# Waiting for a store at gather 31 instead of gather 34, with the gathers before it landed

**Profiler page.** One profiled execution on the slowest core, in us unless ns is written; L12 is line 12 of the kernel. 1 busy time (PEld: TensorE's weight loads), 2 busy tenths in 40 slices (PEclk: granted clock), 3 DMA queues, 4 the chain that ended last, 5 costly groups with the idle time before them and its releaser, 6 DMA issues.

```text
span 641.3 us, 12918 instructions
## 1 busy us (share of the span) xinstructions
PE 593.1 (92%) x3406; PEld 534.1 (83%) x3406; DVE 587.0 (92%) x2492; ACT 499.7 (78%) x1143; POOL 438.6 (68%) x402
## 2 busy tenths in 40 slices
PE   5889299899999999999999999999999999999990
PEld 4777298789889888899899989989999999999990
DVE  6997689999999999999999999999999999889872
ACT  5722155689799788899899989999989999998762
POOL 5677777887887778778788878867877731125432
PEclk9999999999999999999999999999999999999996
DMA  8999462268778678787778788778877876669633
GB/s 267 326 353 224 123 211 57 80 196 251 240 235 255 214 238 243 223 249 250 233 247 243 243 251 246 238 243 252 243 231 235 248 226 194 190 188 317 212 126 127
DMA packets 127952, 143.73 MB, mean 224 GB/s; under 512 B 13958, under 2 KB 116492, under 8 KB 127878
## 3 DMA queue, kind: packets, MB, share of 16 engines
q1 hardware_dynamic: 111558, 116.34, 57.9%
q0 software_dynamic: 15488, 26.19, 14.7%
q10 hardware_dynamic: 832, 0.35, 0.2%
HBM read 106.57 MB, written 51.63 MB: 247 GB/s over the span
## 4 chain that ended last, share of the span: by engine, by line
PE 58%; DVE 15%; POOL 11%; issue 8%; DMA 3%; ACT 1%; ACTq 0%; POOLq 0%; DVEq 0%
PE R L1092 35%; PE A L1082 17%; POOL G L761 8%; DVE X L1472 4%; DVE junk L1187 3%; DVE stats L1478 3%; DVE M L1436 2%; PE R L998 2%; POOL rstd L786 2%; PE pC L1047 2%; DMA cont_dram<-X 1%; DMA c_lin<-c_out 1%; DMA dsw<-in_src,win_i 1%; PE pC L991 1%; PE A L991 0%
## 5 line engine op out<-in xcount | busy, mean ns | idle before, releaser
L1092 PE MATMUL R<-WT,AT 128*128 128x256 f32 x1564 | 401.8, 384 | 6.2 <-ACT AT L913 5.5
L761 POOL DMA_INDIRECT G<-in_x,srcidx x313 | 330.5, 1056 | 94.9 <-issue 78.9
L1092 PEld LDWEIGHTS R<-WT,AT 128*128 128x128 f32 x1564 | 275.8, 191 | 35.0 <-ACT AT L913 8.2
L1082 PE MATMUL A<-M,G 128*128 128x160 f32 x1252 | 222.8, 301 | 0.7 <-DVE M L1436 0.7
L1082 PEld LDWEIGHTS A<-M,G 128*128 128x128 f32 x1252 | 205.3, 191 | 17.0 <-DVE M L1436 0.8
L922 ACT ACTIVATE R<-bn_all,has_col 128x256 f32<-128x256 f32 x391 | 187.0, 479 | 35.8 <-DVE X L1472 34.6
L928 ACT ACTIVATE X<-X,nmr,rstd 128x256 f32<-128x256 f32 x358 | 210.1, 588 | 5.0 <-DVE nmr L1513 5.0
L1472 DVE SCALAR_TENSOR_TENSOR X<-R,X 128x256 f32<-128x256 f32 x391 | 159.9, 409 | 18.5 <-PE R L1092 17.2
L913 ACT COPY AT<-A 128x320 f32<-128x320 f32 x313 | 131.2, 419 | 45.8 <-PE A L1082 34.1
L1478 DVE BATCH_NORM_STATS2 stats<-X 128x6 f32<-128x256 f32 x391 | 160.3, 410 | 0.0
L786 POOL TENSOR_TENSOR rstd<-var_e,power 128x16 f32<-128x16 f32 (+3 forms) x29 | 76.1, 2624 | 82.3 <-DVE var_e L1507 82.0
(11 more groups left out here) (155 smaller groups left out, 258.9 us busy)
## 6 DMA issues: line engine op xcount, KB each, us to landing
X<-in_x SPq DMA_DIRECT2D x97, 512.0 KB, 5.3
out<-X SPq DMA_DIRECT2D x97, 512.0 KB, 3.8
X<-in_edge_attr SPq DMA_DIRECT2D x21, 320.0 KB, 7.0
ea_own<-in_edge_attr SPq DMA_DIRECT2D x18, 320.0 KB, 5.9
G<-in_x,srcidx POOLq DMA_INDIRECT x313, 3.9
X<-in_L_gnn_Wn SPq DMA_DIRECT2D x1, 256.0 KB
X<-in_x SPq DMA_DIRECT2D x1, 256.0 KB
out<-X SPq DMA_DIRECT2D x1, 256.0 KB, 3.9
```

The costliest lines, as they stand in the source:

```text
L761: pool.indirect_dma_start(G[:, g % RG, :], None, x, bass.IndirectOffsetOnAxis(ap=srcidx[:, g:g + 1], axis=0), bounds_check=N - 1, oob_is_e ...
L1082: mm = pe.matmul(A[g % 2][:, c * SPAN:(c + 1) * SPAN], G[:, g % RG, c * P:(c + 1) * P], M[:, g % MR, :], start=True, stop=True)
L1092: mm = pe.matmul(projected(t), AT[:, c, at:at + P], WT[:, c, :], start=False, stop=(c == KC - 1), skip_group_check=True)
```

**Old kernel.**

| | before |
|---|---|
| median of 3 runs | 642.72 us (641.0 to 642.86) |
| profiled execution, its time | 643.01 us |
| its span in the profile | 641.3 us |
| PE busy | 593.1 us (92%) |
| DVE busy | 587.0 us (92%) |
| ACT busy | 499.7 us (78%) |
| POOL busy | 438.6 us (68%) |
| PE busy in 60 to 70 and 70 to 80 us | 3.47 and 3.21 us of 10 each |
| PE busy in 80 to 90 and 90 to 100 us | 10.00 us of 10 each |

**Computes.**

```python
h = x @ Wn.T + bn
e = edge_attr @ We.T + be
a = leaky_relu(sum((h[src] + e) * attn, -1), 0.01)      # one score per edge
m = segment_max(a, dst, N)
a = exp(a - m[dst])
a = a / (segment_sum(a, dst, N)[dst] + 1e-16)
out = relu(segment_sum(h[src] * a[:, None], dst, N))
return layernorm(x + out)
```

**Modification.** Three constants are lowered: the fetch of batch 0's terms moves from gather 34 to gather 31, that of all the terms from gather 36 to gather 33, and the number of gathers ahead of the main loop from 44 to 42. Ahead of the wait for batch 0's store, Pool now also waits until all 31 gathers of `x` that it has issued have landed (8 semaphores, four gathers each, three on the last).

```diff
-CWIN_AT, CW_AT, GATHERED_BEFORE = 34, 36, 44
+CWIN_AT, CW_AT, GATHERED_BEFORE = 31, 33, 42
...
             for g in range(GATHERED_BEFORE):
                 if g == CWIN_AT:
+
+                    for i in range((CWIN_AT + 3) // 4):
+                        pool.wait_ge(s_gather[i], 16 * min(4, CWIN_AT - 4 * i))
                     pool.wait_ge(s_cstore0, 16)
                     windows_to(s_cwin0, cwin[0:BATCHES[0], 0, :], terms[0:CFIRST * EC, :], 0, CFIRST * EC - P)
                 if g == CW_AT:
```

**Predicted.** The prediction took the kernel to be bound, where the change acts, by batch 0's store, Pool's gather of its terms, first softmax and first matmul. It summed 642.72 - 1.5 + 0.5 to about 641.7 us, range 640.0 to 643.6 us.

**Effect.** The edit hardly moved the run time (+0.5%).

| | before | after |
|---|---|---|
| median | 641.71 us (6 runs, 641.0 to 642.86) | 645.03 us (6 runs, 644.33 to 645.34) |
| ratio after to before | | 1.005, 95% interval 1.0039 to 1.0061 |
| profiled execution, its time | 643.01 us | 645.17 us |
| its span in the profile | 641.3 us | 643.4 us |
| store of batch 0's terms issued | 61.16 us | 60.48 us |

The change made the kernel slower by 3.3 us of 642. The profiled execution of before was at the slow end of its runs, so the two traces differ by 2.2 us only. The work is the same (PE 593 us in both); what grew is idle time.

What follows compares the result with a forecast made beforehand.

Steps and rivals of the forecast that it cites:

- The gain at the fetch: Pool's fetch of `cwin`, from 69.33 us to near 67.8 us: at most about 1.5 us gained, 1.5 us counted as likeliest.
- the price for the late `rstd`: First `rstd` on Pool, already late by up to 1.2 us, comes only some 0.2 us earlier: 0.5 us given back.
- the chain of store, fetch and softmax: Ahead of the first matmul: PE idles 11.4 us, DVE waits 5.37 us for `cwin`; PE is always busy from 80 us.
- the store was slow because gathers share the DMA engines: Batch 0's store, 24 KB, needs 8 us beside gathers of x; with fewer gathers it could land sooner.
- gather 30 would land 3.9 us after its issue: Last gather issued ahead of the fetch: lands at about 67.1 us, and Pool starts some 0.7 us later.
- the two gathers fewer ahead of the loop pay back 2.6 us of Pool's time: Ahead of the first `rstd` on Pool: two gathers fewer stand there, returning about 2.6 us of Pool's time.
- The way to the other side: Store lands no earlier, `rstd` comes 1.3 us later, main stage starves: about 644.1 us; slower by over 0.3% had chance 0.18.

**Why the prediction was wrong.**

The measured time is 645.03 us, 3.3 us above that of the kernel before; 641.7 us was forecast, with up to 643.6 us, as a gain of 1.0 us on three runs of the kernel before at 642.72 us (six runs: 641.71 us). The gain at the fetch didn't come, and the price for the late `rstd` was put far too low. The main cause is that a fetch moved three gathers up leaves those three gathers to be issued behind it. Pool can't use the time in which the store is on its way: it was idle for 5.70 us instead of 1.03 us ahead of the fetch. The gathers push back the next thing in Pool's order that others need, the first `rstd`, the scale factors of the first group of 16 tiles. Moving the fetches from gathers 34 and 36 to 31 and 33, with 42 gathers ahead of the loop and no wait for landings in both kernels, put the first `rstd` from 111.98 to 116.43 us and the time from 0.9985 to 1.0049 of the kernel before, by 4.1 us; in the traces these 4.1 us are lost by the fifth of the 29 groups of tiles, 2.9 us of them by the second. The two gathers fewer ahead of the loop, alone in the kernel before, win 1.0 us back (ratio 0.9985), and the wait for landings adds 0.1 us (1.0049 without it, 1.005 with it): together about 3.2 us of the 3.3 us measured.

- **That PE and DVE wait for the chain of store, fetch and softmax, and that a sooner fetch could pay.** The first half holds: PE stood idle for 11.4 us before the first matmul of the main stage, and for 12.7 us after. The second is not enough. Without the wait for landings the fetch did start 0.64 us earlier than in the kernel before, and the kernel was still slower by 0.49% (0.3% to 0.68%). Nor was PE busy all the time from 80 us on: it was from 80 to 100 us, but idle for 1.4 and 1.7 us in the next two stretches of 20 us of the kernel before.
- **That the store was slow because gathers share the DMA engines, so that it would land by 67.1 us.** This step failed first. With no gather behind it at all the store took 6.55 us from its issue to its landing, 7.37 us in the kernel before; while the gathers' queue had 0.1% of the engines' time, this store and the one of the other 96 rows moved 11 GB/s together. In the changed kernel, with three gathers fewer behind it than before, it took 7.8 us. The Trainium skill, in "DMA: Bandwidth & Descriptors", section "Queues, rings and completion order", has a rule that would let the traffic ahead of the store decide: a DMA's increment of its semaphore lands only after every earlier write of the same DMA engine, whatever the queue. Gathers issued ahead of the store were there in each kernel, so no run excludes it for the first microseconds; in the run with no gather behind the store, the trickle from 63 to 65 us, with the gathers gone, shows that data of the store itself was still under way.
- **That gather 30 would land 3.9 us after its issue.** It took 5.72 us. The number was the median of 313 gathers, with 6.3 us as their maximum. This one was issued while the store was on its way, and landed 0.7 us after it; a gather issued when the store was nearly done, in the kernel before with the wait for landings added, took 2.67 us. So the fetch, forecast for 67.8 us, started at 69.94 us, and the 1.5 us of gain became a loss of 0.6 us. This wait was new in the chain but no cost of it shows at the end: the changed kernel without it took 1.0049 of the kernel before, with it 1.005, and both traces reach the last group of tiles within 0.12 us of each other. Put alone into the kernel before, where Pool goes on to gather 33 first, it costs 0.27% (0.14% to 0.41%); the medians are 1.3 us apart.
- **That the two gathers fewer ahead of the loop pay back 2.6 us of Pool's time.** This was right, and worth more than counted at the first `rstd`: alone they bring it from 116.02 to 111.98 us and the kernel to 0.9985 (0.9976 to 0.9994), about 1 us faster. What the sum put at nothing is that fewer gathers ahead of the loop cost something inside it: from the tenth to the thirteenth group of tiles the kernels with 42 need 65.9 to 66.0 us and those with 44 need 64.3 to 64.8 us. And the fetch had moved by three gathers. The net is one gather more between the fetch and `rstd`, 31 instead of 30, and that stretch grew by 1.18 us (47.87 us instead of 46.69 us).
- **The price for the late `rstd`, 0.5 us.** This term was mis-sized, and it is the dearest miss. Its start was wrong: by the fetch at 69.94 us instead of 67.8 us `rstd` had to come 1.9 us later than before (0.61 us of the fetch and 1.3 us of one gather), and it came 1.79 us later. But its size was wrong as well. In the changed kernel without the wait for landings the fetch was 0.64 us sooner than before and the first `rstd` only 0.41 us later, and the time was still 2.9 us above that of the kernel before. In the changed kernel DVE waits 2.5 us for the first `rstd` and ACT 2.2 us for DVE. Against the kernel before its trace is 0.49 us late at the first group of tiles and 2.16 us late at the second. It catches up to 0.78 us at the tenth, and is 1.94 us late at the thirteenth, the part that every kernel with 42 gathers loses.
- **The way to the other side** was named in the prediction, at 644.1 us: the store lands no earlier, and `rstd` comes 1.3 us later. That is what happened, 1.8 us later and 0.9 us above its time. It had been given too little weight, 0.18 for all that is slower by over 0.3%: that the store's length came from the gathers was an assumption, and no row showed it.

What stays open: why the two stores trickle. Their pieces were below 2 KB, but no run changed their size or shape. Also, between the pair of traces only 2.2 us of the 3.3 us can be followed. Why gather 30 takes so long while the store is on its way was not tested either. Why the kernels with 42 gathers lose 1.2 us or more between the tenth and the thirteenth group is open as well: DVE's longest wait for `rstd` there, 1.2 us, is the same with 44 in the kernel before.

**What to carry to other kernels.**

A wait set earlier in an in-order queue takes useful work from the time of waiting and puts it behind the wait. Before moving a fetch up, count the instructions that pass from ahead of it to behind it (here 3, of 1.3 to 1.5 us each), look for the next thing in that queue that others wait for, and look up whether it is already late: here `rstd` was, by 1.2 us. And before making room for a transfer, find out whether it is the neighbours that slow it: here the kernel with no gather issued behind the store said so, 6.55 us instead of 7.37 us.

The engine that orders its gathers and its arithmetic in one queue can be short on both sides. Here 42 gathers ahead of the loop were a little better than 44 with the fetches at their old places, and 38 cost over 1% with the fetches moved. A constant like this is judged over the whole kernel: in the traces 42 won 3.4 us by the tenth group of tiles and lost 1.2 us of it by the thirteenth.

**What the runs showed of the hardware.**

- Of two stores of 73 KB and 24 KB to DRAM, issued together on two hardware queues, the smaller took 6.4 to 7.8 us to land in the eight kernels traced. In a stretch of 2 us with nearly nothing else on the engines the two moved at 11 GB/s together.
- One gather of 128 rows of 1 KB landed 5.72 us after its issue in the changed kernel, with a median of 3.9 us over the 313 gathers of the kernel before. The 8 KB fetch of `cwin` landed in 2.1 us in the kernel before, and in 2.1 to 2.4 us over all kernels. The Trainium skill, in "DMA: Bandwidth & Descriptors", section "Anatomy of one DMA — SWDGE (gpsimd) path", gives about 2.0 us plus the bytes over 436 GB/s for one DMA issued by Pool. The fetch agrees. The gather's 128 KB would be an estimate of 2.3 us by it; the fastest of the 313 took 2.6 us, the others longer, so here the measured landing time decides.
